# Four cross attentions: the shares of the softmax sums are spread by one transpose in step 1 instead of four tiled matmuls in step 0

**Trace summary.** One profiled execution on the slowest core, in us unless ns is written; L12 is line 12 of the kernel. 1 busy time (PEld: TensorE's weight loads), 2 busy tenths in 40 slices (PEclk: granted clock), 3 DMA queues, 4 the chain that ended last, 5 costly groups with the idle time before them and its releaser, 6 DMA issues. The chain is left out here.

```text
span 4138.0 us, 102353 instructions
## 1 busy us (share of the span) xinstructions
PE 3795.1 (92%) x42928; PEld 3190.3 (77%) x42928; DVE 2772.8 (67%) x7205; ACT 2147.9 (52%) x2963; POOL 1597.5 (39%) x1645
## 2 busy tenths in 40 slices
PE   7999999875999999988999999986997999999857
PEld 6888888634888888757788888864996888888646
DVE  5777777665777777743777777755446777777544
ACT  4555555454555555533445455533654555555434
POOL 4444343101323323130666655513773323322146
PEclk9999999987999999988999999986998999999978
DMA  3122123001111111001111111102542111110035
GB/s 96 50 65 57 49 63 112 24 16 43 42 34 37 41 38 33 19 30 36 65 53 53 49 60 55 34 13 74 208 147 73 40 34 41 42 34 26 13 109 174
DMA packets 125594, 235.94 MB, mean 57 GB/s; under 512 B 9920, under 2 KB 114768, under 8 KB 121296
## 3 DMA queue, kind: packets, MB, share of 16 engines
q1 hardware_dynamic: 118032, 175.58, 14.4%
q0 software_dynamic: 7104, 53.81, 3.7%
HBM read 208.39 MB, written 20.97 MB: 55 GB/s over the span
## 5 line engine op out<-in xcount | busy, mean ns | idle before, releaser
L599 ACT COPY prob_t<-ps 128x1024 f32<-128x1024 f32 x512 | 518.4, 1012 | 1162.0 <-PE ps L486 1162.0
L486 PE MATMUL ps<-c_ident,prob 128*128 128x128 f32 (+1 forms) x6656 | 916.5, 279 | 12.7 <-ACT prob L737 9.9
L486 PEld LDWEIGHTS ps<-c_ident,prob 128*128 128x128 f32 (+1 forms) x6656 | 717.5, 141 | 188.7 <-issue 157.2
L737 ACT ACTIVATE prob<-prob,nmx 128x1601 f32<-128x1601 f32 x512 | 828.7, 1625 | 1.2 <-DVE nmx L650 1.1
L502 PE MATMUL ps<-ctx,wk 128*128 128x400 f32 (+1 forms) x3072 | 691.1, 360 | 22.0 <-DVE vals L609 14.1
L516 PE MATMUL ps<-wv,ctx 128*128 128x256 f32 x4992 | 703.8, 289 | 3.1 <-DVE vals L609 3.1
L516 PEld LDWEIGHTS ps<-wv,ctx 128*128 128x128 f32 x4992 | 619.2, 186 | 10.0 <-DVE vals L609 4.0
L641 DVE CUSTOM_DVE_ANT_0 prob<-ps,mk 128x400 f32<-128x400 f32 (+2 forms) x1024 | 526.3, 570 | 112.7 <-PE ps L474 110.3
L644 DVE TENSOR_SCALAR_CACHE_REDUCE prob<-ps 128x400 f32<-128x400 f32 (+2 forms) x1024 | 526.1, 570 | 90.8 <-PE ps L474 90.6
L502 PEld LDWEIGHTS ps<-ctx,wk 128*128 128x128 f32 x3072 | 534.4, 191 | 45.4 <-DVE vals L609 28.5
L599 DVE COPY prob_t<-ps 128x1024 f32<-128x1024 f32 (+1 forms) x384 | 402.4, 1048 | 238.0 <-PE ps L486 237.7
(11 more groups left out here) (352 smaller groups left out, 4272.3 us busy)
## 6 DMA issues: line engine op xcount, KB each, us to landing
raw_ctx<-in_ctx_t SPq DMA_DIRECT2D x120, 400.0 KB, 3.3
raw_ctx<-in_ctx_t SPq DMA_DIRECT2D x60, 402.0 KB, 5.2
raw_ctx<-in_ctx_t SPq DMA_DIRECT2D x60, 399.0 KB, 3.2
mk<-in_mask_f SPq DMA_DIRECT2D x32, 400.2 KB, 5.5
mk<-in_mask_i SPq DMA_DIRECT2D x16, 800.5 KB, 4.4
sorted<-zeros SPq DMA_DIRECT2D x2, 3840.0 KB, 20.6
rows<-sorted SPq DMA_DIRECT2D x30, 256.0 KB, 3.3
done<-done SPq DMA_DIRECT2D x30, 256.0 KB, 2.5
```

The source lines that it names most:

```text
L486: mm = pe.transpose(ps[0:w, turn_bank(u, i) + a, r * P:(r + 1) * P], prob[u % 2][:, r, x * P:x * P + w], cst['ident'][:])
L599: copy(prob_t[0:w, ring(u, i), 0:nb, :], ps[0:w, turn_bank(u, i):turn_bank(u, i) + nb, :]).then_inc(st[sem], 1)
L737: a.activation(prob[h % 2][:, r, :], prob[h % 2][:, r, :], ACT.Exp, bias=nmx[:, r:r + 1], accum_out=den[h % 2][:, r:r + 1]).then_inc(st['e ...
```

**Old kernel.**

| | us |
|---|---|
| median of 3 runs (4133.47 to 4137.56) | 4137.4 |
| span of the profiled execution | 4138.0 |
| TensorE busy in it | 3795.1 (92%) |
| VectorE busy | 2772.8 (67%) |
| ScalarE busy | 2147.9 (52%) |
| GpSimd busy | 1597.5 (39%) |

**Computes.**

```python
q = (x @ Wq + bq) * scale                     # [16, 64, 256] -> 16 heads of 16
k, v = ctx @ Wk + bk, ctx @ Wv + bv           # ctx: [16, 1601, 256]
p = softmax(q_h @ k_h.T + mask)               # per head: [64, 1601]
x = x + concat_h(p @ v_h) @ Wo + bo
```

**Modification.** The four tiles `diag` become one tile `shares` of 4 by 32 columns: GpSimd multiplies `pairblk` (32 columns, repeated for every `r`) by `rden` (repeated 32 times), in one instruction. TensorE then turns this one tile of 128 by 128 into the same place of `HEADS`, with one transpose against the identity. The arithmetic result is the same. `spread_denominators(u - 1)` moves on TensorE from the end of step 0 to step 1, behind `turn(u, 1)`, and `outputs(u - 1)` moves on VectorE from step 0 to step 1, behind `largest(u + 1, 1)`. For the last unit both stay where they were.

```diff
-    diag = st.tile("diag", [P, ROWS, P])
+    shares = st.tile("shares", [P, ROWS, 32])
...
         def spread_denominators(u):
-            pe.wait_ge(*st.at('diag', ROWS * (u + 1)))
+            pe.wait_ge(*st.at('shares', u + 1))
             if u:
                 pe.wait_ge(*st.at('rmask', u))
-            for r in range(ROWS):
-                mm = pe.matmul(ps[32 * r:32 * r + 32, HEADS, 2 * P:3 * P], cst['pairblk'][:], diag[:, r, :], start=True,
-                               stop=True)
-            mm.then_inc(st['rm_mm'], 1)
+            pe.transpose(ps[:, HEADS, 2 * P:3 * P], shares[:].rearrange("p r j -> p (r j)"),
+                         cst['ident'][:]).then_inc(st['rm_mm'], 1)
...
             if attend:
                 turn(u, i)
+            if u >= 1 and i == 1:
+                spread_denominators(u - 1)
             if 6 in pairs:
...
             if u >= 1 and i == 0:
                 for x in (4, 5, 6):
                     weighted(u - 1, x)
-                spread_denominators(u - 1)
...
         def denominators(u):
             v.wait_ge(*st.at('exp', ROWS * (u + 1)))
             if u:
-                v.wait_ge(*st.at('diag', ROWS * u))
+                v.wait_ge(*st.at('shares', u))
...
-            if i == 0 and u >= 1:
+            if i == 1 and u >= 1:
                 outputs(u - 1)
...
-                for r in range(ROWS):
-                    p.tensor_tensor(diag[:, r, :], cst['ident'][:], rden[:, r:r + 1].broadcast_to([P, P]),
-                                    ALU.mult).then_inc(st['diag'], 1)
+                p.tensor_tensor(shares[:], cst['pairblk'][:].unsqueeze(1).broadcast_to([P, ROWS, 32]),
+                                rden[:].unsqueeze(2).broadcast_to([P, ROWS, 32]), ALU.mult).then_inc(st['shares'], 1)
```

More of the change, by code:

```diff
@@ L869, in cross_attention @@
             v_act=4 * B, v_dve=3 * B, q_heads=2 * B, q_hi=B, q_lo=B, s_mm=CH * n, s_out=ROWS * CH * n, nmx=n, exp=ROWS * n,
-            rden=n, diag=ROWS * n, t_mm=STEPS * n, pt_act=4 * n, pt_dve=3 * n, pv_mm=STEPS * n, rm_mm=n, rmask=n, both=n,
+            rden=n, shares=n, t_mm=STEPS * n, pt_act=4 * n, pt_dve=3 * n, pv_mm=STEPS * n, rm_mm=n, rmask=n, both=n,
             heads=n, o_mm=T, x_added=T)
```

**Estimate beforehand.** TensorE's list with its gaps was taken as the bound. Savings of 12.0 (passes and transpose), 21.4 (odd-unit stalls) and 15.0 us (layer 2) made 48 us: median 4089 us, own range 4081 to 4100, upper end 4112.

**After the run.** The edit saved 1.2% of the run time.

The changed kernel takes 4087.9 us (median; 4085.0 to 4096.9), the kernel before 4135.4 us. The ratio is 0.9882, with a 95% interval of 0.9870 to 0.9894: 1.2% faster. The forecast was 4089 us, with 4081 to 4100 as its own range and 4112 as the upper end.

What follows compares the result with a forecast made beforehand.

Steps and rivals of the forecast that it cites:

- What bounds the kernel: Cross attentions' steady units: TensorE busy 99% at clock 1.00, so a stage is as long as TensorE's list with its gaps.
- L541 out of step 0: End of step 0 on TensorE: removing the eight tiled passes saves 0.22 us a unit; the border to the scores stays.
- The transpose into step 1: Step 1 on TensorE, behind eight of its kind: one transpose costs 0.11 us; net with passes removed, 12.0 us saved.
- the border behind L531: Between weighted sum and scores on TensorE: 0.12 us of the 0.34 us that stays when the eight passes go.
- `outputs` behind `largest`: VectorE, step 1: chunk 2's scores in odd units stop waiting 0.51 us; 14 units x 3 layers, 21.4 us saved.
- Layer 2's even units: VectorE reaches chunk 1 sooner, so chunk 2's scores wait no more: 1.0 us net in 15 units, 15.0 us.
- The sum: Whole span: 12.0 + 21.4 + 15.0 = 48 us less, giving 4090 us for the span and 4089 for the median.
- The stalls stay: Rival, chance 0.10: chunk 1's `largest` is late for another reason, only the passes count; 4124 us.
- the transpose costs its length: Rival, chance 0.07: step 1's transpose costs its full length on TensorE, 20 us back; 4109 us.
- A part of the wait moves on: Rival, chance 0.07: GpSimd holds `outputs` in even units, a further 0.5 us in 60 units, 30 us back; 4119 us.
- L687 at over 1 us in even units: Sign of being wrong: this VectorE instruction of `outputs` taking over 1 us in even units after the change.
- The rival for slower: Chance 0.05: GpSimd holds `outputs` on VectorE at every unit; 1.6 us at all 124 units costs 62 us, 4151 us.

Runs made afterwards that it cites:

- the run with three: The changed kernel with its transpose made three times over into the same place: 4114.4 us, ratio 0.9945.

**Why the prediction was right.**

**What bounds the kernel.** Right. TensorE's list, start to start, gave the price of each edit within 0.03 us a unit, and each reached the total. The granted clock stayed at 1.00 in the steady stretches of all four layers (62 to 748, 1038 to 1725, 1990 to 2685 and 3135 to 3821 us of the changed kernel).

**L541 out of step 0.** 0.22 us expected, 1.46 - 1.23 = 0.23 measured. The reading that eight tiled passes cost only twice a transpose kept this term small.

**The transpose into step 1.** 0.11 expected and measured, in the timeline and by the run with three. No wait on `shares` shows. The rule of the Trainium skill (TensorE: Matmul & The Clock Gate, Part 4: PE-mode transpose), 275 ns and not counted by the clock gate, describes its length of 273 ns, but not its price behind others of its form, and the granted clock stayed at 1.00. In step 0 it does cost 0.26 us. The prediction named the border behind L531 only to leave it out; that a second border would make the transpose worthless there was in the expectation for that run, at 0.22 us. The extra cost in step 0 is measured; that it is a border is argued.

**`outputs` behind `largest`.** Right in place and size: 38 us by itself (21.4 + 16.6 computed with the old passes), 20.5 of it shown to be GpSimd's hold on L688 in the odd units, against 21.4 computed for 42 stalls. Layer 2's even units gained 1.12 us in chunk 2's scores and lost 0.21 in chunk 1's, as the prediction had it. One step of its reasoning holds in layers 0, 1 and 3 only: that L688 (now L687) meets the context's split no more. In layer 2 it meets L811, and takes 1.22 us in even units and 0.51 to 0.55 us in most odd ones.

**The sum.** Computed were 48 us; the stages lost 49.6 us and the medians 47.5. The two gains add up: `outputs` alone gives 38 (37.6 in the stages), and the transpose in its place some 10 on top (12.0 in the stages). But the transpose in its old place is worth nothing (+3 us), and the eight passes in the new place eat all that `outputs` gains (+3.5 us).

**The rivals.** "The stalls stay" and "the transpose costs its length" are ruled out by the rows and by a run each. (Of the former's 4138 - 12 - 2 the 2 us have no source in the rows.) "A part of the wait moves on": in even units of layer 0 L687 takes 0.45 us, held by L818 (L819 before), in layer 2 1.22 us, and no wait follows. The prediction had named L687 at over 1 us in even units as a sign of being wrong; in layer 2 it came and cost nothing, since the hold of 0.93 us is inside the 1.1 us of room computed. The rival for slower had its mechanism right; it decides only where that room is gone.

**What to carry to other kernels.**

On an engine that is full, price an instruction by the distance to the next start, and look at its neighbours: here one transpose cost 0.11 us behind other transposes and 0.26 us between two tiled forms, and eight tiled passes 0.22 us behind their kind and 0.53 us between others. A short instruction on a side engine is dear when it stands ahead of the one that frees the busy engine's buffer: ask of each what stands behind it in its own list, and what another engine may do to it there. Look for the idle time just ahead of a wait: here three instructions of 1.0 us in all fitted into it, and no wait followed.

**What was unexpected in the hardware.**

In the run with `outputs` in step 0 TensorE's clock fell again and again in layer 2. In the odd unit shown above it stood idle for 1.36 us, and chunk 2's scores behind that took 2.1 us instead of 0.75. The granted clock was 1.00 from 2320 to 2329, 0.53 from 2329.5 to 2333, that is mostly the lower of the two levels (1.2 GHz), and 1.00 again from 2333 (stretch, its length, the busy time of PE, PEld, DVE, ACT and POOL with their counts, the granted clock, the share of the DMA engines, GB/s):

```profile
2320.00:2329.00 9.00, 7.54 (x93) 5.84 (x92) 5.95 (x18) 2.62 (x3) 5.17 (x5) 1.00 0.15 38
...
2329.50:2333.00 3.50, 3.50 (x14) 3.34 (x14) 2.06 (x8) 1.01 (x1) 0.00 (x0) 0.53 0.00 0
2333.00:2340.00 7.00, 7.00 (x104) 6.11 (x106) 4.65 (x13) 3.59 (x5) 3.97 (x4) 1.00 0.12 24
```

The eight turns then took 2331.05 - 2329.42 = 1.63 us instead of 0.85. The unit before had no fall and the unit behind had one, though TensorE waited about equally long, 0.38 and 0.36 us, ahead of chunk 2's scores:

```profile
2302.38 2.19 PE L474 MATMUL ps<-keys,q_parts 32*128 32x400 f32 x12 [0.38 <-DVE mx L640]
2304.50 1.09 PE L486 MATMUL ps<-c_ident,prob 128*128 128x128 f32 x8
...
2353.78 2.19 PE L474 MATMUL ps<-keys,q_parts 32*128 32x400 f32 x12 [0.36 <-DVE mx L640]
2355.91 1.24 PE L486 MATMUL ps<-c_ident,prob 128*128 128x128 f32 x8
```

From 2355.9 to 2359 the granted clock was 0.63. So the wait ahead of the scores does not decide it alone: of the 14 falls in this layer's steady units 8 came behind a wait of 1.36 us and 6 behind one of about 0.36 us, and five units with 1.36 us had none. In layers 0 and 1, where the same wait is 0.28 us or so, one steady unit had a fall; the units at either layer's end had one each, behind 0.82 us.

What a fall costs can be read from one unit's scores to the next: 2327.29 - 2302.38 = 24.91 us without it, 2353.78 - 2327.29 = 26.49 us with it, 1.6 us more. Thirteen units of layer 2 are that much longer, some 20 us (an estimate, 13 x 1.6). Of the 42 us missing in the forecast for this run about 35 are in this layer, so about 20 of them are the clock's. The rest was not taken apart; L687's 1.37 us in the odd units is in it. What makes the clock fall in one unit and not in the next stays open.
